# All four blocks of the kernel end without GpSimd's drain, and GpSimd waits for two sums of its own

## The chip, the cores and the metric

The kernel runs on the 8 cores of one Trainium2 chip. Each core does one half of the rows of one of four batches, on its own: no data goes from core to core. The metric is device time in microseconds (us) of the slowest of the 8 cores; lower is better.

## The reference

A cross-attention and a quantised feed-forward network, each with a residual. What is computed, cut to its core:

```
x: (4, 1024, 512)   ctx: (4, 1601, 512)   heads 16 x 64   FFN width 1408
q = layernorm(x) @ Wq + bq;  k = ctx @ Wk + bk;  v = ctx @ Wv + bv
a = softmax(q k^T / 8);      x = x + (a v) @ Wo + bo
fp4(t): blocks of 16 along the last axis, scale = max|t| / 6, values rounded to the FP4 grid, times scale
h = silu(fp4(layernorm(x)) @ fp4(w_gate)^T) * (fp4(layernorm(x)) @ fp4(w_up)^T)
x = x + fp4(h) @ fp4(w_down)^T
```

## The kernel before

The program is four stages, one after the other, each a function with one `nc.Block()` of its own. In a block each engine has its own list of instructions, written out by hand, and engines wait for each other by semaphores alone. No engine goes from one stage to the next before all have come to the end of the stage.

**Stage 1, `project`** makes K, V and Q (each product in a high and a low part), writes them to DRAM, and quantises the FFN's weights in between. GpSimd's last work in it is `front.place_max` (L224): two DMAs of 2 KB from its own queue, which put the row maxima of head 0 into the tile that holds head 0's queries. They increment `first_placed`. SyncE's last instruction is the store of the last Q block (L398).

**Stage 2, `attend`** goes over 16 heads of 13 key tiles. TensorE begins with `scores(0)` (L905, L906), which waits for `first_placed`. ScalarE takes the exponentials (L988, L990), VectorE the low parts (L1021) and the maxima of the next heads, GpSimd sums the high parts (L846) and adds the bias of each head (`add_bias`, L831), last for head 15. SyncE waits at its start until every store of stage 1 has landed, and then loads head 2: `key_b` (L201), `query_c` (L858) and the rest.

**Stage 3, `project_out`** multiplies by Wo, normalises, quantises, and prepares the first FFN chunk; GpSimd's last work is `low_of_down` (L1241). **Stage 4, `ffn`** is the feed-forward network; at its end SyncE waits until the output has landed.

Of the kernel before, what the change touches and what calls it, by code (L numbers as in the profile page):

```python
# [25 lines left out]
HEADS, DH = 16, 64  # L26
# [221 lines left out]
def project(nc, x, ctx_t, wq, bq, wk, bk, wv, mask, gu, down, q_parts, k_parts, v_parts, packed, front, ident):  # L248
# [60 lines left out]
    with ExitStack() as ctx:  # L309
# [31 lines left out]
        turned, t_hi, t_lo = m.sem("turned"), m.sem("t_hi"), m.sem("t_lo")  # L341
        a_loaded = [m.sem(f"a_loaded{i}") for i in range(A_RING)]
        quant_step, snapped, packed_done = m.sem("quant_step"), m.sem("snapped"), m.sem("packed_done")
        block = ctx.enter_context(nc.Block())

        def ctx_cols(c):

# [374 lines left out]
def attend(nc, q_parts, k_parts, v_parts, bv, wo, o_all, wo_raw, front, ident):  # L722
# [14 lines left out]
    def pooled(h):  # L737
        return KT - 1 if h < HEADS - 1 else KT - 4

    def summed_by(h, t):  # L740

        return sum(pooled(i) for i in range(h)) + max(t + 1, 2)
# [23 lines left out]
    with ExitStack() as ctx:  # L766
# [27 lines left out]
        o_copied, l_copied, inv_made, o_biased = (  # L794
            m.sem(n) for n in ("o_copied", "l_copied", "inv_made", "o_biased"))
        bv_loaded, wo_loaded = m.sem("bv_loaded"), m.sem("wo_loaded")
        block = ctx.enter_context(nc.Block())

        def use_of(what, head):

# [3 lines left out]
        def out_use(h):  # L804
            return use_of("out", h)
# [8 lines left out]
        @block.gpsimd  # L814
        def _(pool):
            nc.gpsimd.memset(ones[:], 1.0).then_inc(consts, 1)
            nc.gpsimd.memset(halves[:, DH:ROW], 0.0).then_inc(consts, 1)
            nc.gpsimd.tensor_tensor(halves[:, 0:DH], ident[:, 0:DH], ident[:, DH:P], ALU.add).then_inc(consts, 1)
            nc.gpsimd.memset(sum_only[:, 0:DH].bitcast(F32), 0.0).then_inc(consts, 1)
            nc.gpsimd.memset(sum_only[:, DH:ROW].bitcast(F32), 1.0).then_inc(consts, 1)  # L820
            pool.wait_ge(consts, 5)
            front.clear(pool, 2, third)
            pool.wait_ge(front.cleared, 3 * CLEARS)

            def add_bias(h):

                if h == 0:
                    pool.wait_ge(bv_loaded, 16)
                pool.wait_ge(c_freed, out_use(h) + 1)
                rows = o_all[:, :, h * DH:(h + 1) * DH]  # L830
                nc.gpsimd.tensor_tensor(rows, rows, bv_all[:, h * DH:(h + 1) * DH].unsqueeze(1)  # L831
                                        .to_broadcast([P, XT, DH]), ALU.add).then_inc(o_biased, 1)

            for h in range(HEADS):
                for t in range(1, pooled(h)):
                    e = h * KT + t
                    pool.wait_ge(hi_made, e + 1)
                    if t == 1:
                        if h >= 2:

                            pool.wait_ge(c_filled, out_use(h - 2) + 1)
                        nc.gpsimd.tensor_tensor(acc[h % 2][:], p_hi[(e - 1) % HI_RING][:].bitcast(F32),
                                                p_hi[e % HI_RING][:].bitcast(F32), ALU.add).then_inc(summed, 2)
                    else:
                        pool.wait_ge(summed, summed_by(h, t - 1))
                        nc.gpsimd.tensor_tensor(acc[h % 2][:], acc[h % 2][:], p_hi[e % HI_RING][:].bitcast(F32),  # L846
                                                ALU.add).then_inc(summed, 1)
                    if h > 0 and t == OUT_AT + 3:
                        add_bias(h - 1)
            add_bias(HEADS - 1)  # L850

        @block.sync
        def _(sp):
# [309 lines left out]
def project_out(nc, o_all, wo_raw, x, bo, packed, gate_up, down, x1, xt, first, ident):  # L1163
# [19 lines left out]
    with ExitStack() as ctx:  # L1183
# [20 lines left out]
        pool_round, down_lo = m.sem("pool_round"), m.sem("down_lo")  # L1204
        quantised = [m.sem(f"quantised{t}") for t in range(XT)]
        quant = Quantiser(m, nc, DIM, quant_step, 2)
        block = ctx.enter_context(nc.Block())

        def use_of(kind, i):
            return uses.index((kind, i))  # L1210
# [10 lines left out]
        def down_copy(n):  # L1221

            return first.hidden[1 + n - GU][:, 0:WIDE].rearrange("p (k n) -> p k n", n=P)

        @block.sync
        def _(sp):
            sp.dma_start(bo_all[:], bo.rearrange("(o n) -> o n", o=1).to_broadcast([P, DIM])).then_inc(bo_loaded, 16)
            sp.dma_start(x1[:], x.rearrange("(t p) n -> p t n", p=P)).then_inc(x_loaded, 16)

        @block.gpsimd  # L1230
        def _(pool):
            def add_bias(t):
                nc.gpsimd.tensor_tensor(x1[:, t, :], x1[:, t, :], bo_all[:], ALU.add).then_inc(x_biased, 1)

            def round_tile(t):
                quant.round(pool, nc.gpsimd, xq[t], t % 2, slice(0, DIM), (t + 1) * QUANT_STEPS, pool_round, 2 * t,
                            quantised[t])

            def low_of_down(n):
                pool.wait_ge(copied, n - GU + 1)  # L1240
                nc.gpsimd.tensor_tensor(turner.target(1, items[n]), down_copy(n), turner.target(0, items[n]).bitcast(F32),  # L1241
                                        ALU.subtract).then_inc(down_lo, 1)

            for n in range(3):
                turner.scale(pool, n, items[n])
            pool.wait_ge(bo_loaded, 16)
            pool.wait_ge(x_loaded, 16)
            add_bias(0)
            add_bias(1)
            for n in (3, 4):  # L1250
                turner.scale(pool, n, items[n])
            add_bias(2)
            add_bias(3)
            turner.scale(pool, 5, items[5])
            round_tile(0)
            for n in (6, 7, 8):
                turner.scale(pool, n, items[n])
            round_tile(1)
            round_tile(2)
            low_of_down(6)  # L1260
            turner.scale(pool, 9, items[9])
            for n in (7, 8, 9):
                low_of_down(n)

        @block.tensor
        def _(pe):
# [123 lines left out]
def ffn(nc, packed, gate_up, down, x1, xt, out, first, ident):  # L1390
# [40 lines left out]
    with ExitStack() as ctx:  # L1431
# [11 lines left out]
        turned, t_hi, t_lo = turner.turned, turner.hi, turner.lo  # L1443
        quant_step, snap_step, h_ready, down_made, y_ready, stored = (
            m.sem(n) for n in ("quant_step", "snap_step", "h_ready", "down_made", "y_ready", "stored"))
        block = ctx.enter_context(nc.Block())
        QS = 7

        def wide(s):
# [179 lines left out]
def build(nc, x, ctx_t, mask, wq, bq, wk, bk, wv, bv, wo, bo, w_gate_up, w_down, out):  # L1629
    def scratch(name, shape):  # L1630
        return nc.dram_tensor(name, shape, F32, kind="Internal").ap()

    q_parts = scratch("dram_q_parts", (2, FEATS, SEQ))
    k_parts = scratch("dram_k_parts", (2, FEATS, KPAD))
    v_parts = scratch("dram_v_parts", (2, KT, P, FEATS))
    with ExitStack() as ctx:
        m = Memory(nc, ctx, "kept")
        packed = PackedWeights(m)
        ident = m.sb("ident", [P, P])
        with ExitStack() as both:  # L1640
            front = Front(Memory(nc, both, "front", side="right"), nc)
            project(nc, x, ctx_t, wq, bq, wk, bk, wv, mask, w_gate_up, w_down, q_parts, k_parts, v_parts, packed, front, ident)
            o_all = m.sb("o_all", [P, XT, FEATS])
            wo_raw = m.sb("wo_raw", [P, FEATS // P, DIM])
            attend(nc, q_parts, k_parts, v_parts, bv, wo, o_all, wo_raw, front, ident)
        x1 = m.sb("x1", [P, XT, DIM])
        xt = [m.sb(f"xt_{part}", [P, DK, SEQ], F32R) for part in ("hi", "lo")]
        gate_up = [[m.sb(f"gate_up{i}_{part}", [P, DK, 2, CHUNKS[0][1] * P], F32R) for part in ("hi", "lo")]
                   for i in range(1)]
        first = Hidden(m)  # L1650
        down = [[m.sb(f"down0_{part}", [P, CHUNKS[0][1], DIM], F32R) for part in ("hi", "lo")]]
        project_out(nc, o_all, wo_raw, x, bo, packed, gate_up, down, x1, xt, first, ident)
        gate_up += [[m.sb(f"gate_up1_{part}", [P, DK, 2, CHUNKS[0][1] * P], F32R) for part in ("hi", "lo")]]
        down += [[m.sb(f"down1_{part}", [P, CHUNKS[0][1], DIM], F32R) for part in ("hi", "lo")]]
        ffn(nc, packed, gate_up, down, x1, xt, out, first, ident)
# [29 lines left out]
```

## Time and profile before

| | us |
|---|---|
| median of 3 runs | 690.6 (688.97 to 692.53) |
| the profiled execution | 692.63 |
| its span on the slowest core (core 2) | 690.8 |
| spans of the 8 cores | 683.7 to 690.8 |
| engine with the most busy time | PE, 630.7 (91%) |

The span is the time from the first to the last instruction of a core. The profiled execution's own time is 1.8 us above it. The names of the engines in the profile are PE (TensorE matmul), PEld (TensorE weight load), DVE (VectorE), ACT (ScalarE), POOL (GpSimd) and SP (SyncE); a q behind a name (POOLq) is the engine's instruction queue, where drains, events and DMA issues stand.

### The profile page before, as it was taken

To read this page: it belongs to the slowest core of one execution; us is meant where nothing else is said; L and a number is where in the kernel's file an instruction comes from. 1 tells how busy PE (TensorE), PEld (TensorE's weight loads), DVE (VectorE), ACT (ScalarE), POOL (GpSimd) and SP (SyncE) were. 2 spreads that over 40 slices of the span, in tenths; PEclk is the share of its full clock that TensorE was granted. 3 is DMA by queue.
4 is the path that set the end of the run, shared out by engine and by line. 5 is a ranking of instruction groups with operands and counts; after the bars stand their busy time and mean duration, and the time that the engine had idled before them with its cause. 6 is when DMAs were issued, how large, how long until landed. Compare 5 with 4: busy or idle time off the path is not lost. (4 is left out here: it accounts for less than half of the span.)

```text
span 690.8 us, 9738 instructions; the slowest of 8 cores (683.7 to 690.8 us)
## 1 busy us (share of the span) xinstructions
PE 630.7 (91%) x3151; PEld 521.0 (75%) x3151; DVE 548.8 (79%) x1007; ACT 348.2 (50%) x636; POOL 450.9 (65%) x394
## 2 busy tenths in 40 slices
PE   4989899879886999999999999999998975899997
PEld 4889788667764777777777777777767864799996
DVE  3399599998865988888888899888746889867675
ACT  4343223232314877777778788777875241222221
POOL 2028486585945987787777787777855565865752
PEclk9999999999998999999999999999998997999999
DMA  7979868679898956566666655654212000000001
GB/s 165 327 255 234 306 223 281 229 237 322 225 250 219 217 126 137 129 131 151 152 152 152 140 124 131 135 131 103 66 58 77 1 0 1 0 1 1 2 1 61
DMA packets 63461, 97.62 MB, mean 141 GB/s; under 512 B 6065, under 2 KB 43058, under 8 KB 63410
## 3 DMA queue, kind: packets, MB, share of 16 engines
q1 hardware_dynamic: 61122, 88.34, 47.8%
q0 software_dynamic: 2288, 8.66, 4.4%
q8 instruction: 25, 0.41, 0.3%
q14 instruction: 26, 0.21, 0.1%
HBM read 63.87 MB, written 32.00 MB: 139 GB/s over the span
## 5 line engine op out<-in xcount | busy, mean ns | idle before, releaser
L846 POOL TENSOR_TENSOR att_acc<-att_acc,att_p_hi 128x512 f32<-128x512 f32 x157 | 202.2, 1288 | 36.6 <-ACT att_p_hi L988 17.8
L988 ACT ACTIVATE att_p_hi<-att_s_bank 128x512 fp32r<-128x512 f32 x208 | 124.9, 601 | 63.0 <-PE att_s_bank L906 57.7
L1021 DVE TENSOR_TENSOR att_p_lo<-att_s_bank,att_p_hi 128x512 fp32r<-128x512 f32 x208 | 140.0, 673 | 13.2 <-ACT att_s_bank L990 12.2
L990 ACT ACTIVATE att_s_bank<-att_s_bank 128x512 f32<-128x512 f32 x208 | 124.8, 600 | 0.0
L240 DVE TENSOR_REDUCE front_pmax<-att_c_bank 128x1 f32<-128x512 f32 x175 | 117.4, 671 | 5.7 <-PE att_c_bank L230 5.7
L465 POOL TENSOR_TENSOR proj_a<-proj_a,proj_magic 128x1024 f32<-128x1024 f32 (+1 forms) x19 | 40.0, 2103 | 67.3 <-DVE proj_magic L657 67.1
L525 PE MATMUL proj_obank<-proj_w_hi,front_arena 128*128 128x512 f32 x208 | 69.0, 409 | 2.1 <-DVE front_stage L688 2.1
L525 PE MATMUL proj_obank<-front_arena,proj_w_hi 128*128 128x384 f32 (+2 forms) x224 | 60.9, 354 | 6.9 <-DVE front_stage L690 6.9
L905 PE MATMUL att_s_bank<-front_arena 128*128 128x512 f32 x143 | 60.2, 421 | 6.2 <-PEq L309 5.9
L906 PE MATMUL att_s_bank<-front_arena 128*128 128x512 f32 x143 | 57.2, 400 | 0.0
L916 PE MATMUL att_o_bank<-att_p_hi,front_arena 128*128 128x512 f32 x143 | 56.8, 398 | 0.0
L926 PE MATMUL att_l_bank<-att_p_lo,front_arena 128*66 128x512 f32 x143 | 54.7, 394 | 0.0
L230 PE MATMUL att_c_bank<-front_arena 128*128 128x512 f32 x115 | 47.1, 411 | 3.5 <-DVE front_nmax_rows L1035 3.3
L525 PEld LDWEIGHTS proj_obank<-proj_w_hi,front_arena 128*128 128x128 f32 x208 | 40.6, 195 | 12.4 <-DVE front_stage L688 2.6
L525 PEld LDWEIGHTS proj_obank<-front_arena,proj_w_hi 128*128 128x128 f32 x224 | 42.8, 198 | 8.4 <-DVE front_arena L611 4.0
L525 PE MATMUL proj_obank<-proj_w_lo,front_arena 128*128 128x512 f32 x104 | 42.3, 407 | 0.0
L588 ACT ACTIVATE front_stage<-proj_obank,proj_bk 128x384 fp32r<-128x384 f32 (+2 forms) x32 | 18.8, 594 | 46.2 <-DMA dram_k_parts<-front_stage 41.1
L525 PE MATMUL proj_obank<-front_arena,proj_w_lo 128*128 128x384 f32 (+2 forms) x112 | 39.3, 351 | 0.0
L905 PEld LDWEIGHTS att_s_bank<-front_arena 128*128 128x128 f32 x143 | 27.4, 192 | 15.7 <-issue 7.3
L586 ACT ACTIVATE front_stage<-proj_obank 128x512 fp32r<-128x512 f32 x26 | 15.1, 597 | 47.6 <-DMA dram_v_parts<-front_stage 30.9
L1471 POOL TENSOR_TENSOR kept_hidden<-kept_hidden,ffn_magic 128x384 f32<-128x384 f32 (+1 forms) x16 | 15.0, 940 | 34.6 <-DVE ffn_magic L1603 34.6
L230 PEld LDWEIGHTS att_c_bank<-front_arena 128*128 128x128 f32 x115 | 22.1, 192 | 18.2 <-DVE front_nmax_rows L1035 7.6
(234 smaller groups left out, 1607.3 us busy)
## 6 DMA issues: line engine op xcount, KB each, us to landing
dram_v_parts<-front_stage SPq DMA_DIRECT2D x26, 512.0 KB, 4.2
front_arena<-dram_k_parts SPq DMA_DIRECT2D x33, 400.5 KB, 6.6
front_arena<-dram_v_parts SPq DMA_DIRECT2D x11, 832.0 KB, 9.4
dram_k_parts<-front_stage SPq DMA_DIRECT2D x16, 384.0 KB, 4.2
proj_a<-in_w_gate_up POOLq DMA_DIRECT2D x11, 512.0 KB, 6.6
front_arena<-dram_q_parts SPq DMA_DIRECT2D x36, 128.0 KB, 7.3
att_val<-dram_v_parts SPq DMA_DIRECT2D x5, 832.0 KB, 8.9
dram_q_parts<-front_stage SPq DMA_DIRECT2D x8, 512.0 KB, 10.4
```

Source lines behind the costliest of these rows:

```text
L230: return nc.tensor.matmul(bank[:], tiles.query_c[:, qt * P:(qt + 1) * P], tiles.key_b[:, c * self.WIDE:(c + 1) * self.WIDE], start=True, s ...
L240: return self.nc.vector.tensor_reduce(self.pmax[h % 2][:, qt, c:c + 1], bank[:], AX.X, ALU.max)
L465: nc.gpsimd.tensor_tensor(slot, slot, mag, ALU.add).then_inc(snapped, 1)
L525: last = nc.tensor.matmul(bank[:, 0:n], lhs, rhs, start=(k == 0 and s == v == 0), stop=(k == DK - 1 and s == 1))
L846: nc.gpsimd.tensor_tensor(acc[h % 2][:], acc[h % 2][:], p_hi[e % HI_RING][:].bitcast(F32), ALU.add).then_inc(summed, 1)
L905: nc.tensor.matmul(bank[:], tiles.key_a[:, keys], tiles.query_a[:], start=True, stop=False)
L906: nc.tensor.matmul(bank[:], tiles.key_b[:, keys], tiles.query_b[:], start=False, stop=True).then_inc(scored, 1)
L916: nc.tensor.matmul(o_bank[h % O_RING][:], heads[h % HEAD_RING].val[:, t, 0:2 * DH], p_hi[e % HI_RING][:], start=(t == 0), stop=(t == KT - ...
L926: nc.tensor.matmul(l_bank[0:ROW, :], heads[h % HEAD_RING].val[:, t, DH:DH + ROW], p_lo[e % LO_RING][:], start=(t == 0), stop=(t == KT - 1) ...
L988: nc.scalar.activation(p_hi[e % HI_RING][:], s_bank[e % S_RING][:], ACT.Exp, scale=DH ** -0.5).then_inc(hi_made, 1)
L990: nc.scalar.activation(s_bank[e % S_RING][:], s_bank[e % S_RING][:], ACT.Exp, scale=DH ** -0.5).then_inc(exped, 1)
L1021: nc.vector.tensor_tensor(p_lo[e % LO_RING][:], s_bank[e % S_RING][:], p_hi[e % HI_RING][:].bitcast(F32), ALU.subtract).then_inc(lo_made, 1)
```

## The change

```diff
@@ project
-        block = ctx.enter_context(nc.Block())
+        block = ctx.enter_context(nc.Block(no_gpsimd_drain=True))
@@ attend
-        block = ctx.enter_context(nc.Block())
+        block = ctx.enter_context(nc.Block(no_gpsimd_drain=True))
...
             add_bias(HEADS - 1)
+            pool.wait_ge(o_biased, HEADS)
@@ project_out
-        block = ctx.enter_context(nc.Block())
+        block = ctx.enter_context(nc.Block(no_gpsimd_drain=True))
...
             for n in (7, 8, 9):
                 low_of_down(n)
+            pool.wait_ge(down_lo, 4)
@@ ffn
-        block = ctx.enter_context(nc.Block())
+        block = ctx.enter_context(nc.Block(no_gpsimd_drain=True))
```

The two waits are carried by the branch with which GpSimd leaves its list. GpSimd's instructions at the end of stage 2, before (-) and after (+); the second branch of each, which leads into stage 3, waits for the barrier:

```order
-L766 UNCONDITIONAL_BRANCH
-L1230 UNCONDITIONAL_BRANCH [waits barrier_Pool_Activation_PE_DVE_SP_gather]
-L1137 TENSOR_TENSOR out_scaled<-kept_gu_grid,kept_gu_scale 128x512 x3
-L1233 TENSOR_TENSOR kept_x<-kept_x,out_bo_all 128x512 [waits out_x_loaded,out_bo_loaded]
...
+L766 UNCONDITIONAL_BRANCH [waits att_o_biased]
+L1231 UNCONDITIONAL_BRANCH [waits barrier_Pool_Activation_PE_DVE_SP_gather]
+L1138 TENSOR_TENSOR out_scaled<-kept_gu_grid,kept_gu_scale 128x512 x3
+L1234 TENSOR_TENSOR kept_x<-kept_x,out_bo_all 128x512 [waits out_x_loaded,out_bo_loaded]
```

The order is the same, the branch has a wait, and the line numbers behind it are up by one or two. The drains and events themselves are not in this listing.

## Rows read from the trace of the kernel before

**Rows 1.** The page's first lines: span; busy us, share and instructions of each engine.

```profile
span 690.8 us, 9738 instructions; the slowest of 8 cores (683.7 to 690.8 us)
...
PE 630.7 (91%) x3151; PEld 521.0 (75%) x3151; DVE 548.8 (79%) x1007; ACT 348.2 (50%) x636; POOL 450.9 (65%) x394
```

**Rows 2.** One core of all: span and mean granted clock.

```profile
core 7: 689.6 us, clock 0.967
```

**Rows 3.** A wait of the whole span: us in total, times, longest.

```profile
PE att_s_bank L905 <- PEq L309: 5.9, 1, 5.9
```

**Rows 4.** Queue instructions at stage 1's end, core 2: ns min/median/max, start us.

```profile
L309 POOLq EVENT_SEMAPHORE  x2: 17/17/17, 215.3 to 215.4; - x2
...
L309 POOLq DRAIN  x1: 7874/7874/7874, 207.4 to 207.4; - x1
...
L309 DVEq DRAIN  x1: 791/791/791, 210.6 to 210.6; - x1
...
L309 SPq DRAIN  x1: 128/128/128, 213.0 to 213.0; - x1
```

**Rows 5.** GpSimd's two copies of the maximum rows (L224), core 2.

```profile
L224 POOL DMA_DIRECT2D front_arena<-front_nmax_rows x2: 529/536/544, 207.0 to 207.5; - x2
...
DMA to landing us min/median/max: 5.9/6.4/6.9
```

**Rows 6.** Timeline, core 2: start us, us, instruction, idle before it.

```profile
215.54 1.28 ACT L988 ACT_TABLE_LOAD   x1 [5.03 <-PEq L309]
...
215.71 0.29 PEld L905 LDWEIGHTS att_s_bank<-front_arena 128*128 128x128 f32 x1 [6.35 <-issue]
```

**Rows 7.** The same line L309 on core 4.

```profile
L309 POOLq DRAIN  x1: 6962/6962/6962, 207.7 to 207.7; - x1
...
L309 SPq DRAIN  x1: 129/129/129, 214.8 to 214.8; - x1
```

**Rows 8.** L309 and L224 on core 7.

```profile
L309 POOLq DRAIN  x1: 7155/7155/7155, 208.5 to 208.5; - x1
...
L224 POOL DMA_DIRECT2D front_arena<-front_nmax_rows x2: 529/536/544, 208.0 to 208.6; - x2
...
DMA to landing us min/median/max: 5.7/5.9/6.1
```

**Rows 9.** Busy us by stretch, core 2; then PEclk, DMA share, GB/s.

```profile
215.40:221.30 5.90, 5.57 (x13) 4.33 (x14) 2.64 (x5) 4.53 (x8) 5.35 (x14) 0.50 0.44 119
...
577.80:690.80 113.00, 104.66 (x608) 96.38 (x608) 80.47 (x174) 26.68 (x58) 68.20 (x76) 0.96 0.03 10
```

**Rows 10.** The last stage's stretch on core 1.

```profile
576.90:688.40 111.50, 102.74 (x608) 94.45 (x608) 80.39 (x174) 26.69 (x58) 68.17 (x76) 0.97 0.03 10
```

**Rows 11.** First use of head 2's tiles; landing of its query copies (L858).

```profile
L230 PEld LDWEIGHTS att_c_bank<-att_key_b,att_query_c x60: 186/188/192, 226.2 to 467.0; 128*128 128x128 f32 x60
...
L858 SPq DMA_DIRECT2D att_query_c<-dram_q_parts x5: 590/597/814, 219.0 to 442.4; - x5
...
DMA to landing us min/median/max: 4.6/5.1/6.2
```

**Rows 12.** Stage 2's end (L766) and the last bias sum (L831).

```profile
L766 POOLq DRAIN  x1: 830/830/830, 520.1 to 520.1; - x1
...
L831 POOL TENSOR_TENSOR kept_o_all<-kept_o_all,front_stage x16: 722/744/750, 249.0 to 520.1; 128x256 f32<-128x256 f32 x16
```

**Rows 13.** Stage 3's end (L1183) and the program's end (L1431).

```profile
L1183 POOLq DRAIN  x1: 1277/1277/1277, 570.2 to 570.2; - x1
...
L1183 DVEq DRAIN  x1: 725/725/725, 577.0 to 577.0; - x1
...
L1431 POOLq DRAIN  x1: 726/726/726, 682.6 to 682.6; - x1
...
L1431 SPq COMPARE_BRANCH  x1: 33/33/33, 690.5 to 690.5; - x1
...
L1431 SPq DRAIN  x1: 7/7/7, 690.6 to 690.6; - x1
```

## Prediction

> **What bounds the kernel now.** The page's first lines come first: TensorE is busy for 630.7 us of a span of 690.8 us, 91%, and nothing else is above 79% [rows 1]. GpSimd has 65%. So an edit that touches only GpSimd's list can gain only where TensorE stands still and GpSimd is what it stands still for. The slowest core sets the time, and others are close behind, core 7 with 689.6 us [rows 2], so a gain must come on several cores.
>
> The list of waits then says where TensorE waits for the barrier: 5.9 us at one place, the end of stage 1 [rows 3]. The queue instructions of that line show who comes last. GpSimd's drain starts at 207.4 and takes 7.874 us, so it ends at 215.3; VectorE's ends at 210.6 + 0.8 = 211.4, SyncE's at 213.0 + 0.13 = 213.1 [rows 4]. The two events of GpSimd that open the barrier stand at 215.3 and 215.4. Here the drain is what the whole core waits for, by 215.3 - 213.1 = 2.2 us.
>
> What the drain waits for is in the rows of L224: two small DMAs from GpSimd's own queue, issued at 207.0 and 207.5, which land 5.9 and 6.9 us after their issue; the later one can land at 207.5 + 6.9 = 214.4 at the latest [rows 5]. The drain's end is 0.9 us behind that. On core 7 it is the same: landing at the latest at 208.6 + 6.1 = 214.7, end of the drain at 208.5 + 7.2 = 215.7, 1.0 us later [rows 8].
>
> TensorE can't use all of the 2.2 us, because `scores(0)` waits for those same two DMAs by `first_placed`. This wait is hidden behind the barrier now and comes to light when the drain is gone. It is the next thing that is late.
>
> **The change, part by part.**
>
> *End of stage 1 (L309).* Before, TensorE's first weight load stands at 215.71 [rows 6], 0.4 us after the drain's end: two events of GpSimd, TensorE's own event and branch. After, the barrier opens 0.3 to 0.4 us after SyncE's arrival at 213.1, at about 213.5, and TensorE stands in the wait for `first_placed` until 214.4. I give it 0.1 us from there to the weight load, the distance at which GpSimd's two events follow each other (215.3 to 215.4, rows 4 again). So the load stands at 214.5 and the gain is 215.7 - 214.5 = **1.2 us**. ScalarE's table load of 1.28 us, now at 215.54 [rows 6], moves up to about 213.6 and ends at 214.9, before the first score is there (two matmuls, 1.2 us from the load), so it costs nothing. By core: on core 7 the sum is the same within 0.1. On core 4 SyncE's drain ends at 214.8 + 0.1 = 214.9 and GpSimd's at 207.7 + 7.0 = 214.7, so nothing is to be had there [rows 7]; but that core is not the slowest.
>
> Bounds of this term: nothing, as on core 4, if SyncE's last store is as late on the slowest core; and 2.2 us if TensorE were held by the barrier alone. I take 1.2 because the landing stands in the rows of the two cores that matter.
>
> At this place a rule bears on the size. The rows show 5.9 to 6.9 us for a copy of 2 KB [rows 5]. The Trainium skill, page "DMA: Bandwidth & Descriptors", section "Anatomy of one DMA — SWDGE (gpsimd) path", has a fit of 2.0 us plus the bytes over 436 GB/s for a DMA from GpSimd. By that the second copy would land at about 209.5, TensorE would be held by SyncE at 213.1 alone, and the gain would be the upper bound, an estimate of 2.2 us by that page. The trace does not agree with it here, and the sum goes by the trace.
>
> *What is late next in stage 2.* SyncE waits at its start for the landing of all stores of stage 1, which the drain does not move. Its copy of head 2's queries is issued at 219.0 and lands at most 6.2 us later, at 225.2; TensorE first reads these tiles at 226.2 [rows 11]. If TensorE is 1.2 us earlier, it wants them at 225.0. That takes back between 0 and 0.2 us; I take 0.1, the middle. GpSimd, which also enters stage 2 up to 2.2 us earlier, is not waited for there.
>
> *End of stage 2 (L766).* GpSimd's last sum starts at 520.1 and takes 0.74 us, to 520.8; its drain, dispatched with it, ends at 520.1 + 0.83 = 520.9 [rows 12]. So the drain adds 0.1 us to a sum that has to end anyway. The new wait ends with the same sum, and the branch that carries it has to run behind it, where it ran beside it before. Nothing stands behind the branch but the barrier; all engines wait for it. The nearest row for such a branch is SyncE's at the program's end: it starts at 690.5, and the drain behind it at 690.6 [rows 13], 0.1 to 0.2 us. Removed 0.1, added 0.1 to 0.2: I take a loss of 0.05, with bounds from a gain of 0.1 to a loss of 0.2.
>
> *End of stage 3 (L1183).* GpSimd's drain is from 570.2 to 571.5; VectorE's ends at 577.0 + 0.7 = 577.7 [rows 13]. VectorE's work hides the drain and the new wait with 6 us to spare. At nothing, unless VectorE's last tile were 6 us earlier. What is left is the extra event of VectorE behind its drain. Two events of one queue follow each other by 0.1 us [rows 4]; bounds 0 to 0.1, I take a loss of 0.1.
>
> *End of the program (L1431).* GpSimd's drain is over at 682.6 + 0.7 = 683.3 and SyncE arrives at 690.6 [rows 13]. Hidden by 7 us. SyncE's extra event costs 0 to 0.1; I take 0.1.
>
> The sum: -1.2 + 0.1 + 0.05 + 0.1 + 0.1 = -0.85, rounded to **-0.9 us**. Against the profiled execution: 692.63 - 0.9 = 691.7, and its span from 690.8 to 689.9. The median of the runs shown is 690.6, 2.0 below the profiled one, so I forecast 690.6 - 0.9 = **689.7 us**. That is 0.13%, less than the about 0.5% by which a measurement of this kernel can tell a change from none.
>
> **The rivals.**
>
> *No gain at all: what held the barrier is replaced at once.* Either SyncE's last store comes as late as on core 4 [rows 7] on the core that then is slowest, or GpSimd's queue stays busy with its two DMAs although no drain asks for them, so that its event comes no earlier; the change would then not do what it says. The small losses of the last three ends stay: 690.6 + 0.25 = 690.9. For it: one core of the three looked at is of that kind. Against it: the drain's end follows the landing, not the issue, whose instruction took 0.5 us. 15 in 100.
>
> *The maximum rows land sooner, and only SyncE holds the barrier.* Then 2.2 instead of 1.2: 690.6 - 2.2 + 0.35 = 688.8. Against it are the two cores' landings. 6 in 100.
>
> *The clock comes back.* TensorE starts stage 2 at the lower level: 0.50 of full speed, 1.2 GHz, for 5.9 us, in which it did 13 matmuls and was busy for 5.57 us [rows 9]; before that it had stood still for 5.9 us [rows 3]. If its pause of 4.7 us no longer made it fall, the stretch would need half of that busy time: up to 2.8 us on top, 690.6 - 0.9 - 2.8 = 686.9. Against it: ScalarE's two passes over each tile fill that stretch nearly as well, 4.53 of 5.9 us. 7 in 100.
>
> *Slower: the clock falls once more elsewhere.* When TensorE's work shifts against the moments at which the chip grants its clock, a stretch at the lower level can come or go. The place is the last stage: on core 2 it took 113.0 us at a mean clock of 0.96 [rows 9], on core 1, with the same 608 matmuls, 111.5 us at 0.97 [rows 10]. So one such stretch costs 1.5 us. If the slowest core gets one that it had not: 690.6 - 0.9 + 1.5 = 691.2, slower than before. It decides as soon as it costs more than the 0.9 gained, which is one stretch. The Trainium skill, page "TensorE: Matmul & The Clock Gate", Part 1, says that the number of slow matmuls varies from run to run of one kernel; the trace agrees as far as two cores with one program differ. Against it: core 2, the slowest, has this stretch already. 14 in 100.
>
> **How the numbers follow.** The forecast has 58 in 100, the rivals 15, 6, 7 and 14. The likeliest case gives 689.7. The range reaches up to the slower rival at 691.2 and down to the 688.8 of the second; the clock's 686.9 is left out (7 in 100), and on each side I add 1.1 for the runs themselves: the three of before lie 1.6 and 1.9 from their median, and a median of three moves by about six tenths of that. That gives 687.7 to 692.3. *Faster* by over 0.5% means 687.1 or less: the returned clock, and no other case: 6 in 100. *Slower* by over 0.5% means 694.1 or more: no case gives it, only several stretches at the lower clock at once: 3 in 100. *The same*: 91 in 100.
>
> **What would show it.** Right: at L309 no drain of GpSimd; its two events about 0.1 to 0.3 us behind SyncE's drain; TensorE's first load of L905 about 0.1 us behind the landing of L224, its idle time there 4.7 instead of 5.9 us on core 2, and ScalarE's table load a full microsecond ahead of it. At L766 the events of GpSimd 0.1 to 0.3 us behind its last sum. At L1183 and L1431 nothing but one event more per engine. Wrong: TensorE's idle time at L309 still 5.9 us, with SyncE or GpSimd last; or a first stretch of stage 2 at full clock; or a stage 2 that is longer, from release to release, by what stage 1 gained, which would mean that head 2's tiles or another transfer took it back. The forecast would be wrong by more than its range if the drains cost something that the profile does not show as a wait.

## The result, and the profile after

The kernel after takes 693.21 us, median of 20 runs (690.21 to 745.12), the kernel before 690.96 (20 runs beside it). The ratio is 1.0025, 95% interval 1.0014 to 1.0035: 0.25% slower, where a gain of 0.9 us was forecast, and the median lies 0.9 us above the range. A few runs of either in which the chip was disturbed are left out of ratios and means here.

The time is that of the slowest of eight cores, and there the two kernels part. The mean span over all cores and runs is 685.65 us after (19 runs) and 685.64 before (32 runs, those beside experiments 1 to 4): unchanged. The mean of each run's slowest core is 691.10 after and 689.45 before, 1.65 us more (689.3 to 689.9 in the three sessions of the table below). So there are two questions: where did the gain of the average core go, and what makes one core of eight late?

The page's first lines after, to set against [rows 1], and four cores; their TensorE does the same work:

```profile
span 691.6 us, 9752 instructions; the slowest of 8 cores (680.8 to 691.6 us)
...
PE 631.1 (91%) x3151; PEld 520.9 (75%) x3151; DVE 550.6 (80%) x1007; ACT 348.8 (50%) x636; POOL 451.4 (65%) x394
```

```profile
core 2: 683.0 us, clock 0.973
...
core 5: 691.6 us, clock 0.965
core 6: 682.0 us, clock 0.972
core 7: 688.4 us, clock 0.973
```

From here on the slowest core after is core 5. Line numbers behind the second edit are up by one (L906 was L905), and by two behind the third.

**Stage 1's end** went as forecast. The queue instructions of L309, to set against [rows 4], and GpSimd's copies, against [rows 5]:

```profile
L309 SPq EVENT_SEMAPHORE  x2: 17/17/17, 208.9 to 209.1; - x2
L309 POOLq EVENT_SEMAPHORE  x2: 17/17/17, 209.0 to 209.1; - x2
...
L309 SPq DRAIN  x1: 89/89/89, 208.8 to 208.8; - x1
```

```profile
L224 POOL DMA_DIRECT2D front_arena<-front_nmax_rows x2: 529/536/544, 203.0 to 203.5; - x2
L224 SPq DMA_DIRECT2D front_arena<-front_nmax_rows x2: 609/649/689, 224.1 to 224.8; - x2
...
DMA to landing us min/median/max: 5.4/5.6/5.8
```

GpSimd has no drain; its events stand 0.1 us behind SyncE's drain. The second copy lands at 203.5 + 5.8 = 209.3, and the timeline (start us, us, instruction, idle before) has TensorE's first load 0.1 us behind it:

```profile
209.19 1.28 ACT L989 ACT_TABLE_LOAD   x1 [2.41 <-PEq L309]
...
209.42 0.29 PEld L906 LDWEIGHTS att_s_bank<-front_arena 128*128 128x128 f32 x1 [3.80 <-issue]
```

On seven of the eight cores the distance from that landing to the load is 0.10 us; on core 7 SyncE comes last. In the mean of the eight cores, TensorE starts 1.72 us behind the end of SyncE's drain, where it was 2.88 before: 1.2 us gained. Yet head 1's first scores start 21.13 us behind that drain, and 21.03 before. Nothing of the gain is left 20 us later.

**What took it back** is a wait of TensorE's at head 1's first scores, for head 1's maximum rows. The list of waits between 205 and 240 us, core 5, and its timeline:

```profile
PE att_s_bank L906 <- DMA front_arena<-front_nmax_rows: 7.3, 2, 3.9
```

```profile
228.08 0.40 PE L230 MATMUL att_c_bank<-att_key_b,att_query_c 128*128 128x512 f32 x1
232.36 0.60 PE L906 MATMUL att_s_bank<-front_arena 128*128 128x512 f32 x1 [3.88 <-DMA front_arena<-front_nmax_rows]
232.75 0.63 PE L907 MATMUL att_s_bank<-front_arena 128*128 128x512 f32 x1
```

The second of its two waits is 3.9 us, the first is the start of the stage. Behind it a matmul takes 0.63 us instead of 0.40. The two stretches by window, columns as in [rows 9]:

```profile
209.40:232.30 22.90, 18.38 (x65) 12.42 (x65) 17.59 (x31) 15.09 (x27) 19.92 (x24) 0.87 0.84 206
232.50:235.90 3.40, 3.40 (x9) 2.42 (x10) 1.20 (x2) 1.44 (x3) 0.00 (x0) 0.51 1.00 217
...
578.40:691.50 113.10, 104.90 (x608) 96.57 (x608) 80.54 (x174) 26.82 (x58) 68.19 (x76) 0.96 0.03 10
```

```profile
215.70:233.80 18.10, 17.72 (x65) 12.73 (x65) 15.07 (x28) 14.41 (x26) 16.42 (x22) 0.85 0.78 190
```

The last row is the same 65 matmuls on core 2 before, which took 18.1 us; after, core 5 needs 22.9. The stretch behind has a granted clock of 0.51, the lower level of 1.2 GHz, right after the standstill of 3.9 us. From head 1 to the end of stage 2 core 5 needs 288.3 us, and the other seven 286.8 to 286.9: the stretch costs 1.5 us. Stage 4 (third row) is as on core 2 before [rows 9].

Why the rows land late is in SyncE's list. Its rows on core 5 after:

```profile
L875 SPq EVENT_SEMAPHORE  x2: 17/2908/5799, 209.2 to 209.3; - x2
```

```profile
L213 SPq DMA_DIRECT2D att_val<-dram_v_parts x1: 572/572/572, 219.3 to 219.3; - x1
...
DMA to landing us min/median/max: 5.1/7.5/10.0
```

```profile
L887 SPq DMA_DIRECT2D front_stage<-in_bv x1: 4105/4105/4105, 219.9 to 219.9; - x1
...
DMA to landing us min/median/max: 11.8/11.8/11.8
```

and of core 2 before:

```profile
L874 SPq EVENT_SEMAPHORE  x2: 17/1458/2900, 215.5 to 215.6; - x2
```

```profile
L213 SPq DMA_DIRECT2D att_val<-dram_v_parts x1: 589/589/589, 223.8 to 223.8; - x1
```

```profile
L886 SPq DMA_DIRECT2D front_stage<-in_bv x1: 3558/3558/3558, 224.4 to 224.4; - x1
...
DMA to landing us min/median/max: 9.4/9.4/9.4
```

```profile
L224 SPq DMA_DIRECT2D front_arena<-front_nmax_rows x2: 614/650/687, 228.9 to 229.7; - x2
```

SyncE waits for all stores of stage 1 (5.8 us here, 2.9 before, counted from the barrier), then issues head 2's loads, head 2's values (L213, 832 KB), the bias (512 KB, written to all 128 partitions) and only then head 1's maximum rows. Nothing in the change moves the landing of the stores: SyncE's first load stands 5.3 us behind its own drain after, in the mean of the eight cores, and 5.0 before. So against TensorE's start the bulk is later. The values are issued at 219.3 - 209.4 = 9.9 us behind it, before at 223.8 - 215.7 = 8.1; in the mean of the cores 8.5 and 6.7. The rows themselves are issued hardly later, 14.3 and 13.9 us behind TensorE's start, since they wait for their maxima: what grew is what still travels ahead of them. Three things follow on core 5. The issue of the bias holds SyncE for 4.1 us, so the rows, whose maxima were ready at 223.1, are issued at 224.1 and 224.8. They then travel beside the 1.3 MB issued ahead of them: the bias is in at 219.9 + 11.8 = 231.7, and TensorE is let go at 232.3, 7.5 us behind the rows' second issue. Before, on core 2, the bias was in at 224.4 + 9.4 = 233.8, just as TensorE came to head 1, and it waited for 0.11 us. Over the eight cores that wait, counted from the end of the low part of VectorE that the same load needs, is 0.15 us in the mean before (0.05 to 0.66) and 1.29 after (0.05 to 4.08). It is worst where SyncE's drain comes late: 1.17, 1.63, 4.08 and 2.02 on the four latest cores, 0.05 to 0.72 on the other four.

The ends of stages 2, 3 and 4 after, core 5, to set against [rows 12, 13]:

```profile
L766 POOLq EVENT_SEMAPHORE  x2: 17/17/17, 520.6 to 520.6; - x2
...
L766 POOLq COMPARE_BRANCH  x1: 41/41/41, 520.4 to 520.4; - x1
```

```profile
L831 POOL TENSOR_TENSOR kept_o_all<-kept_o_all,front_stage x16: 722/742/747, 249.0 to 519.6; 128x256 f32<-128x256 f32 x16
```

```profile
L1184 POOLq COMPARE_BRANCH  x1: 33/33/33, 572.0 to 572.0; - x1
L1184 DVEq DRAIN  x1: 725/725/725, 577.5 to 577.5; - x1
```

```profile
L1433 SPq COMPARE_BRANCH  x1: 33/33/33, 691.1 to 691.1; - x1
L1433 SPq DRAIN  x1: 7/7/7, 691.3 to 691.3; - x1
```

GpSimd's branch is at the end of its last sum, 519.6 + 0.74, and its events 0.2 us behind.

**Stage 3** is longer in the profiled run: 57.1 to 57.8 us on seven of the eight cores, where before it was 56.6 to 57.0 on seven (on the eighth of each 56.7 and 57.6). The timelines of core 5 after and of core 2 before, at the last low part of Wo:

```profile
527.94 3.52 POOL L1234 TENSOR_TENSOR kept_x<-kept_x,out_bo_all 128x512 f32<-128x512 f32 x2 [3.08 <-DMA kept_x<-in_x]
...
528.20 2.12 DVE L1371 TENSOR_TENSOR out_w_lo<-kept_wo_raw,out_w_hi 128x1024 fp32r<-128x1024 f32 x1
```

```profile
528.58 1.21 DVE L1369 TENSOR_TENSOR out_w_lo<-kept_wo_raw,out_w_hi 128x1024 fp32r<-128x1024 f32 x1
...
529.21 2.98 POOL L1233 TENSOR_TENSOR kept_x<-kept_x,out_bo_all 128x512 f32<-128x512 f32 x2 [3.96 <-DMA kept_x<-in_x]
```

Where GpSimd's bias sum starts ahead of VectorE's subtraction, the latter takes 2.12 instead of 1.21 us; where it starts behind it, 1.21. The sum's start is the landing of `x`, which varies by over a microsecond. The Trainium skill has a rule for this (page "SBUF — State Buffer", section "Who interferes with whom"): a VectorE instruction with two inputs in SBUF and a GpSimd one that reads SBUF exclude each other, and whichever is first holds the other up. The trace agrees both ways. VectorE is held up by 0.9 us here; and GpSimd's first sum, 1.29 us alone, takes up to 2.4 us on the cores where VectorE's subtraction started first.

### The profile page after: what moved, and what is told of

Same layout as the page of the kernel before. It is cut to its first block and busy times, and to the rows that moved or that the text cites. A ratio compares the mean times of both kernels' runs of the same rounds, so it can differ in the third digit from the quotient of the medians.

```text
span 691.6 us, 9752 instructions; the slowest of 8 cores (680.8 to 691.6 us)
## 1 busy us (share of the span) xinstructions
PE 631.1 (91%) x3151; PEld 520.9 (75%) x3151; DVE 550.6 (80%) x1007; ACT 348.8 (50%) x636; POOL 451.4 (65%) x394
## 5 line engine op out<-in xcount | busy, mean ns | idle before, releaser
L906 PE MATMUL att_s_bank<-front_arena 128*128 128x512 f32 x143 | 60.8, 425 | 7.5 <-DMA front_arena<-front_nmax_rows 7.3
L907 PE MATMUL att_s_bank<-front_arena 128*128 128x512 f32 x143 | 57.6, 403 | 0.0
L906 PEld LDWEIGHTS att_s_bank<-front_arena 128*128 128x128 f32 x143 | 27.6, 193 | 17.9 <-issue 9.5
L842 POOL TENSOR_TENSOR att_acc<-att_p_hi 128x512 f32<-128x512 f32 x16 | 20.7, 1295 | 25.9 <-issue 20.7
```

The costliest lines, as they stand in the source:

```text
L906: nc.tensor.matmul(bank[:], tiles.key_a[:, keys], tiles.query_a[:], start=True, stop=False)
L907: nc.tensor.matmul(bank[:], tiles.key_b[:, keys], tiles.query_b[:], start=False, stop=True).then_inc(scored, 1)
```

## The experiments

Each was timed beside the kernel before, in three sessions: 1 to 4, 5 to 8, 9 and 10. "Mean core" and "slowest" are the means over all runs of the spans of all cores, and of each run's slowest core; the standard error of a "slowest" is 0.2 to 0.6 us. Waits and clocks were read in one execution of each kernel.

| kernel | ratio to before | 95% interval | mean core | slowest |
|---|---|---|---|---|
| before (32, 27 and 18 runs, by session) | 1 | | 685.6, 685.8, 685.4 | 689.5, 689.9, 689.3 |
| after | 1.0025 | 1.0014 to 1.0035 | 685.65 | 691.10 |
| 1 only stage 1's drain gone | 1.0038 | 1.0018 to 1.0058 | 687.45 | 691.92 |
| 2 only the other three gone | 1.0002 | 0.9990 to 1.0015 | 685.34 | 689.12 |
| 3 after, bias sum later | 1.0014 | 0.9999 to 1.0028 | 685.75 | 689.93 |
| 4 after, rows first | 0.9958 | 0.9932 to 0.9984 | 684.45 | 687.04 |
| 5 before, rows first | 0.9986 | 0.9967 to 1.0005 | 685.31 | 689.02 |
| 6 after, rows first, bias sum later | 0.9964 | 0.9943 to 0.9984 | 684.50 | 687.53 |
| 8 as 4, values ahead of head 2 | 0.9996 | 0.9973 to 1.0018 | 683.70 | 689.17 |
| 9 as 4, values behind head 2 | 0.9960 | 0.9944 to 0.9975 | 682.09 | 686.41 |
| 10 as 9, with all drains | 0.9965 | 0.9951 to 0.9979 | 683.31 | 686.74 |

**1 and 2. The change in two parts.** The first keeps the change in `project` alone, the second in the other three functions.

```diff
@@ experiment 1, against after: attend, project_out and ffn
-        block = ctx.enter_context(nc.Block(no_gpsimd_drain=True))
+        block = ctx.enter_context(nc.Block())
...
-            pool.wait_ge(o_biased, HEADS)
...
-            pool.wait_ge(down_lo, 4)
@@ experiment 2, against after: project
-        block = ctx.enter_context(nc.Block(no_gpsimd_drain=True))
+        block = ctx.enter_context(nc.Block())
```

> Only stage 1 ends without GpSimd's drain; the other three ends are as before, and GpSimd has no new wait. Theory 1 (the time is given back at the start of head 1: its maximum rows, issued by SyncE behind head 2's values and the bias, land when that bulk has landed, so an earlier TensorE only waits longer, at most 4 us): TensorE's first load of L905 is again 2 to 3 us behind SyncE's drain instead of 3 or more, the wait at head 1's first scores is 0.6 to 4 us on most cores, and the ratio to before is 0.999 to 1.003. Theory 2 (the loss is a clash of GpSimd's first bias sum with VectorE's last low part of Wo in stage 3, 0.9 us on the cores that have it, brought on by what the ends of stages 2 to 4 lack): the clash is as rare as before, 2 of 8 cores, and the ratio is below 1.000. Rival (the extra event of each engine, 0.1 us at each of four ends): a quarter of the loss stays, ratio 1.0005.

> Stage 1 keeps GpSimd's drain; the ends of stages 2, 3 and 4 are without it, with both new waits. Theory 1: the wait at head 1 is as before (0.05 to 0.7 us) and nothing of the loss is left but stage 3: ratio 1.000 to 1.001. Theory 2: stage 3 has the clash on 5 or more of 8 cores and is 57.4 us on the mean of cores instead of 56.9; ratio 1.001 to 1.002. Rival (extra events): three quarters of the loss, ratio 1.001 to 1.002, with stage 3 at 56.9 us.

The loss comes with the removal at stage 1: without that drain alone the kernel is 0.38% slower, above the 1.003 that was expected at most, and without the other three no difference is seen (the interval still allows a loss of 0.15%, so what the extra events cost stays open below that). In experiment 2 the wait at head 1 is 0.45 us in the mean, but 1.4 and 1.75 on two cores, above the 0.7 that was expected, and 3 cores have the clash of stage 3, not 5. In experiment 1 the wait is 1.20 us in the mean (up to 2.60). But its mean core is 1.8 us worse than before, more than the wait explains. The drain at the end of stage 2, kept here, shows why:

```profile
L766 POOLq DRAIN  x1: 2565/2565/2565, 520.2 to 520.2; - x1
```

It takes 2.57 us on all eight cores, and 0.83 before [rows 12]. The rest, from head 1 to the end of stage 2, is 289.0 us in the mean, and 286.9 before. So a part done alone isn't a part of the whole here: a drain left out made the next one dearer. And the 0.38% are not the loss of the changed kernel, which has no drain at the end of stage 2.

**3. GpSimd's bias sum behind VectorE's last low part of Wo**, to take away the clash of stage 3.

```diff
@@ project_out, ahead of add_bias(0), against after
+            pool.wait_ge(w_lo, WO_PARTS)
```

> The changed kernel, and in stage 3 GpSimd's first bias sum waits until VectorE has made the last low part of Wo. Theory 2: no core has the long low part (2.1 us instead of 1.2) and stage 3 is 56.7 us or less on every core, 0.5 us below the changed kernel's mean; ratio to before 1.000 to 1.001. Theory 1 alone: the loss stays, ratio 1.002 to 1.003. If the late sum itself delays TensorE, stage 3 is longer than 57 us.

No core has the clash; core 2, as an example:

```profile
525.95 1.21 DVE L1372 TENSOR_TENSOR out_w_lo<-kept_wo_raw,out_w_hi 128x1024 fp32r<-128x1024 f32 x1
```

```profile
527.34 2.52 POOL L1234 TENSOR_TENSOR kept_x<-kept_x,out_bo_all 128x512 f32<-128x512 f32 x2 [4.72 <-DVE out_w_lo L1372]
```

Stage 3 is 56.7 to 57.0 us on all cores, but the kernel is no faster than after by more than the intervals allow; 1.0014 lies between what the two theories expected. The three slowest cores, with 689.1 to 689.6 us, are the three with waits of 3.1 to 3.6 us at head 1. Two of them fell to the lower clock there. Over all executions with a profile, TensorE waited 2.2 to 4.1 us at this place on seven cores; on five of them a stretch at the lower clock followed, at once or within some 1.5 us, on two it did not, and behind the shorter waits there was none.

**4 and 5. Head 1's maximum rows ahead of head 2's values and the bias** in SyncE's list, without the drains and with them.

```diff
@@ attend, SyncE's list, against after (4) and against before (5)
                     load(ahead)
+                    if h == 1:
+                        place_max(h)
...
-                place_max(h)
+                if h > 1:
+                    place_max(h)
```

> The changed kernel, and in stage 2 SyncE issues head 1's maximum rows ahead of head 2's values and of the value bias, instead of behind them. Theory 1: the rows land within 4 us of their issue, the wait at head 1's first scores is gone (under 0.2 us on every core), stage 2 from TensorE's first load to the release is 304.5 to 305.5 us on all cores, and the ratio to before is 0.996 to 0.999. Theory 2 alone: the wait was no cause, ratio 1.001 to 1.003.

> The kernel before, with all its drains, and only SyncE's order changed: head 1's maximum rows ahead of head 2's values and of the value bias. If the rows alone made the run before this one fast (0.9958), this one is as fast. Theory 1: TensorE starts 1.3 us later than without the drain, and that stays: mean span of the cores 1 to 1.3 us above that run (685.4 to 685.8), as in the kernel before, the slowest core 1 us below before; ratio 0.997 to 0.9995.

This is the decisive pair. TensorE's wait at head 1 is 0.05 us on all cores in both. With the drains the order is worth 0.14%, within its interval of nothing. Without them it turns 1.0025 into 0.9958, a little more than was expected. And in this order the gain of stage 1's end is kept: TensorE starts 3.01 us behind SyncE's drain in experiment 5 and 1.56 in experiment 4, and head 1 starts 20.95 and 19.56 us behind it. The mean core goes from 685.31 to 684.45 and the slowest from 689.02 to 687.04, about what the drains were expected to bring. The two ran in different sessions, and their ratios' intervals overlap, so the size of that gain is known only roughly; that the order decides it without the drains is clear. On core 3 of experiment 4 SyncE's drain came latest of its eight cores, at 213.9. The rows (L224), the bias (L889) and TensorE at head 1:

```profile
L224 SPq DMA_DIRECT2D front_arena<-front_nmax_rows x2: 685/686/687, 227.2 to 227.9; - x2
```

```profile
L889 SPq DMA_DIRECT2D front_stage<-in_bv x1: 819/819/819, 229.1 to 229.1; - x1
```

```profile
231.93 0.39 PE L230 MATMUL att_c_bank<-att_key_b,att_query_c 128*128 128x512 f32 x1
232.15 0.39 PE L909 MATMUL att_s_bank<-front_arena 128*128 128x512 f32 x1
```

The rows are issued as their maxima are ready, at 227.2, ahead of the bias, and TensorE goes on at full clock.

**6. Both: rows first and the bias sum later.** The diffs of 3 and 4 together, on after.

> The changed kernel with the maximum rows first in stage 2, and GpSimd's first bias sum of stage 3 behind VectorE's last low part of Wo. If the clash in stage 3 costs 0.9 us on some of the cores, the mean span is 0.1 to 0.5 us below that with the rows alone (684.5), ratio 0.994 to 0.996; if it never sits on the slowest core, 0.996.

Stage 3 is 56.8 us on all eight cores, and the time is that of experiment 4 within the intervals. So the clash doesn't decide the kernel's time; in experiment 4 one core of eight had it.

**7. Drains kept at the ends of stages 3 and 4 only.** With one execution to compare, 690.63 us, it says nothing of a gain; it is here for the drain.

```diff
@@ project_out and ffn, against after
-        block = ctx.enter_context(nc.Block(no_gpsimd_drain=True))
+        block = ctx.enter_context(nc.Block())
```

> Stages 1 and 2 end without GpSimd's drain, stages 3 and 4 with it. With stage 1 alone changed, GpSimd's drain at the end of stage 2 took 2.6 us instead of 0.83. Theory (the first drain behind GpSimd's DMAs has some 1.7 us of work of its own, whenever it comes): the drain at the end of stage 3 takes 2.5 to 3.0 us instead of 1.28, hidden behind VectorE's 6 us, and stage 3 is not longer. Rival (the 2.6 us had to do with the end of stage 2): 1.28 us as before.

```profile
L1184 POOLq DRAIN  x1: 1782/1782/1782, 568.0 to 568.0; - x1
```

The drain of stage 3, now the first of the four ends, takes 1.78 us on all cores, and 1.28 on seven of eight before [rows 13]. That is neither the 2.5 to 3.0 us of the theory nor the 1.28 of the rival. And the eighth core of before, core 4, has about this length with every drain in place:

```profile
L1183 POOLq DRAIN  x1: 1832/1832/1832, 570.3 to 570.3; - x1
```

So has half of the cores of experiment 1. What makes a drain dearer stays open; VectorE hides the 0.5 us.

**8, 9 and 10. Head 1's values out of stage 1.** SyncE loads them (832 KB) near the end of stage 1, ahead of the last stores. In 8 they go to the front of stage 2's list, in 9 behind head 2's tiles; 10 is 9 with all four drains and without the two waits.

```diff
@@ against experiment 4: project, SyncE's list (8, 9, 10)
-                if outs[o] == queries[6]:
-                    front.load_val(sp, 1, front.head(1), v_parts, 1)
@@ attend, SyncE's list: experiment 8
+            load_val(1)
             for i in range(Front.STAGES):
@@ attend, SyncE's list: experiments 9 and 10
                     load(ahead)
                     if h == 1:
+                        load_val(1)
                         place_max(h)
```

> The changed kernel with head 1's maximum rows first in stage 2, and besides the load of head 1's values (832 KB) moved from SyncE's list in stage 1, right ahead of GpSimd's two small DMAs, to the start of stage 2. If those DMAs take 6 us because they stand behind that load, they land within 4 us now, before or with SyncE's drain, TensorE starts 0.4 to 0.5 us behind SyncE's drain on most cores instead of 1.6 on the mean, and the mean span falls by another 0.8 to 1.2 us: ratio 0.993 to 0.996. If they are slow for the stores and not for the load, no change against 0.996.

> The kernel after, with head 1's values (832 KB) no longer loaded in stage 1: SyncE issues them in stage 2 behind all of head 2's loads, then head 1's maximum rows, then head 2's values and the bias. In the run where they stood ahead of head 2's tiles, SyncE's drain came 2 us earlier on half of the cores, but two late cores stood still 1.5 us for head 2's queries, fell to the lower clock there, and stood 3 us more for head 1's maximum rows. Theory A (a stall in stage 2's first 20 us is made by what the same SyncE queue carries ahead of the tile that is waited for, and the clock falls behind the stall): behind head 2's tiles the values hold nobody up; no wait of TensorE over 0.5 us between its start and head 1's first scores on any core, no stretch at the lower clock behind it, head 1 starts 18 to 19 us behind SyncE's drain on the late cores too; core mean about 682, slowest core about 685, ratio to before 0.992 to 0.995. Rival B (the late cores are late because the whole chip's memory is busy while the other cores load, whatever the order in one queue): the two or three last cores still stall over 1 us for head 2's tiles or head 1's rows, slowest core about 689, ratio 0.998 to 1.001.

> The kernel before, with GpSimd's drains, and the same order of SyncE's loads: head 1's values behind head 2's tiles, then head 1's maximum rows. Theory A (the drain costs what the first stage's end shows, about 1.2 us or more, once nothing behind it takes the gain back): 1.2 to 2 us slower than the same kernel without drains; TensorE starts 0.9 us or more behind the landing of its first maximum rows plus 0.4. Rival B (the drain is worth nothing on the slowest core in any order): within 0.5 us of the same kernel without drains.

Experiment 8 brings down the mean core but not the slowest, and misses the range that was expected. GpSimd's two copies land in 3.6 to 5.9 us there, instead of 5.5 to 7.8 in experiment 4. On core 1 (688.9 us) the waits between 205 and 240 us, and the timeline, say where:

```profile
PE att_s_bank L908 <- DMA front_arena<-front_nmax_rows: 3.0, 1, 3.0
PE att_c_bank L230 <- DMA att_query_c<-dram_q_parts: 1.5, 1, 1.5
```

```profile
222.91 0.56 PE L230 MATMUL att_c_bank<-att_key_b,att_query_c 128*128 128x512 f32 x1 [1.51 <-DMA att_query_c<-dram_q_parts]
223.27 0.63 PE L908 MATMUL att_s_bank<-front_arena 128*128 128x512 f32 x1
```

The 3.0 us are the start of the stage. The 1.5 us are head 2's queries, issued behind the values: a standstill, then matmuls of 0.63 us. (The record of what was expected of 9 puts the 3.0 us at head 1's rows instead, which the timeline does not bear out.) Cores 1 and 5 (1.3 us) have it, and they are the slowest two; core 6, the third, waits 1.0. In 9 it is gone: head 1 starts 17.7 to 19.0 us behind SyncE's drain on all cores, none stands still for a DMA in between or falls to the lower clock, the mean core is at 682.09 and the slowest at 686.41 us. The same bytes from one queue, in four orders, make a slowest core of 691.1 (after), 689.2 (8), 687.0 (4) and 686.4 (9). Theory A of experiment 9 holds for the waits; its slowest core is 1.4 us above what was expected, and its ratio just above the expected range.

Experiment 10 measures the drains by themselves, in an order that takes nothing back. The mean core is 683.31 - 682.09 = 1.2 us longer with the drains. On its core 1:

```profile
L309 POOLq DRAIN  x1: 5643/5643/5643, 201.7 to 201.7; - x1
```

```profile
L224 POOL DMA_DIRECT2D front_arena<-front_nmax_rows x2: 529/536/544, 201.3 to 201.8; - x2
...
DMA to landing us min/median/max: 4.6/4.6/4.6
```

```profile
207.79 0.29 PEld L907 LDWEIGHTS att_s_bank<-front_arena 128*128 128x128 f32 x1 [4.12 <-issue]
```

The rows of L224 had landed at 201.8 + 4.6 = 206.4 and SyncE's drain had ended at 206.2; the drain holds all until 207.3. But in the metric of the kernel, the slowest core, experiments 9 and 10 differ by 0.3 us, less than the noise of some 1 us, and the ratios, 0.9965 and 0.9960, can't be told apart. The 1.2 to 2 us of theory A are not there; rival B, within 0.5 us, is what was measured. Part of the reason can be read: of the two slowest cores of experiment 10, core 0 has SyncE last, its drain ends at 212.9 and TensorE starts at 213.3, as on core 4 before [rows 7]. On the other, core 4, GpSimd's drain is last by 1.3 us, so the full reason stays open.

## Why the prediction was wrong

- **End of stage 1: right, and so was its size.** 1.2 us were forecast and 1.16 measured, as the mean of TensorE's start against SyncE's drain in one execution of each kernel. The same difference is 1.45 us from experiment 5 to 4 and 0.94 from 10 to 9, whose mean cores differ by 1.2. The bound of nothing (SyncE last) holds on the latest cores of 9 and 10. The landing of 5.4 to 5.8 us on core 5, 5.4 to 7.4 on all, not the 2.0 us of the Trainium skill's page "DMA: Bandwidth & Descriptors", section "Anatomy of one DMA — SWDGE (gpsimd) path", set the gain again.
- **"What is late next in stage 2": the step that failed.** It had priced SyncE's copy of head 2's queries, at 0.1 us. That term was right in kind: core 5 waits 0.28 us for them at 220.8, a little above the bound of 0.2. What was not followed is the rest of the same list: head 1's maximum rows, behind head 2's values and the bias. They wait for the stores that the drain does not move. They cost 1.29 - 0.15 = 1.1 us in the mean, which alone cancels the 1.2, and on core 5 3.9 us and a stretch at the lower clock of 1.5 us. Experiments 4 and 5 show that it is this. The trace before had the signs: a wait of 0.05 to 0.66 us at that place, and on core 2, the slowest, the bias in at 233.8 with head 1 due at 233.85, so no slack.
- **The median as a cost per core.** The sum was made for one core and laid on the median of the slowest. A gain of 1.2 us and a loss of 1.1 leave the mean core where it was; but the loss is unequal, and the maximum of eight follows the unequal part. That is how the profiled execution reads, and experiment 4, without these waits, brings the slowest core down by 4.1 us; for the other runs no waits are on record.
- **End of stage 2:** forecast a loss of 0.05, within a gain of 0.1 and a loss of 0.2. The barrier opened 0.2 us behind GpSimd's last sum before and 0.3 after, a loss of 0.1: right.
- **Ends of stages 3 and 4:** the cover of 6 us held; the events cost no more than 0.1 each, as far as the rows show. The clash in stage 3 was no term of the sum. It met 6 of 8 cores after and 2 of 8 before; over all profiled executions where the bias sum was free, it met 9 of 32 cores with a drain at the end of stage 2 and 19 of 48 without. Whether the drain's absence makes it more frequent stays open; experiment 6 shows that it doesn't move the time measurably.
- **The rivals:** none of them happened as described. TensorE still starts stage 2 at the lower level, at 0.50 for 5.9 us on core 5. The slower one had the right sign and price (a stretch at the lower clock, 1.5 us) but the wrong place and cause: stage 4, by chance, where it was stage 2, behind a standstill. The prediction's list of what would show it wrong has the case, "a stage 2 that is longer [...] another transfer took it back", without a chance of its own.

## What to carry to other kernels

When a barrier opens sooner, follow every list that starts behind it to its first long wait, and ask what in each hangs on something that the barrier didn't set. A gain for one engine makes any engine that stays where it was late by as much. Tiles that are needed soon go ahead of bulk in a queue, whatever the order in which they were made ready. And where the slowest of several cores counts, ask what a change does to the late cores: an equal gain and an unequal loss of the same mean end as a loss.

## What the runs showed of the hardware

- GpSimd's drain has no fixed length. Behind two fresh copies it ends 0.91 us after their landing, on all eight cores of before and of experiment 10. At the end of stage 2 it takes 830 ns if stage 1 was drained (before) and 2565 ns if it was not (experiment 1), on all eight cores each, hundreds of microseconds after the last of those copies. At the end of stage 3 it takes some 1280 or 1830 ns with drains ahead of it, and 1782 without. Why is not shown.
- A VectorE subtraction of 128x1024 from SBUF takes 1.21 us, and 1.7 to 2.3 us if a GpSimd sum was first.
- The issue of a DMA is not always short: that of the bias held SyncE for 4.1 us on core 5 after, and for 0.8 us on core 3 of experiment 4, with a landing of 8.4 instead of 11.8 us. The values (832 KB) were just ahead of it in both; in experiment 4 they came later and behind the rows. Which of this matters was not tried.
